# Graph network on one core: the work between two layers, with masked sums placed earlier, turned tiles read in PSUM, and one exponential in place of four

**Trace summary.** One profiled execution on the slowest core, in us unless ns is written; L12 is line 12 of the kernel. 1 busy time (PEld: TensorE's weight loads), 2 busy tenths in 40 slices (PEclk: granted clock), 3 DMA queues, 4 the chain that ended last, 5 costly groups with the idle time before them and its releaser, 6 DMA issues. The chain is left out here.

```text
span 3491.4 us, 44851 instructions
## 1 busy us (share of the span) xinstructions
PE 2120.5 (61%) x11023; PEld 1607.1 (46%) x11023; DVE 2834.2 (81%) x8912; ACT 1653.6 (47%) x5452; POOL 2295.5 (66%) x2371
## 2 busy tenths in 40 slices
PE   6746876777777377777656666663544444444442
PEld 1125665666666266666445555553333333333331
DVE  8966796999999778888869999998676776777675
ACT  0015776666666378888736666665111111111111
POOL 7777777665565177777367556550777777777774
PEclk7768897888888688888867788776666666666665
DMA  3149855555555255665433333331211111111110
GB/s 62 26 106 279 242 173 146 141 144 145 146 138 141 84 159 174 181 177 172 148 81 102 106 102 96 105 102 43 57 48 45 48 49 45 45 48 49 46 40 21
DMA packets 413495, 372.10 MB, mean 107 GB/s; under 512 B 259419, under 2 KB 265807, under 8 KB 413237
## 3 DMA queue, kind: packets, MB, share of 16 engines
q1 hardware_dynamic: 335501, 295.73, 28.1%
q0 software_dynamic: 75520, 73.10, 10.8%
q10 hardware_dynamic: 2216, 0.42, 0.1%
HBM read 206.51 MB, written 167.29 MB: 107 GB/s over the span
## 5 line engine op out<-in xcount | busy, mean ns | idle before, releaser
L551 POOL DMA_INDIRECT T<-rows,rowL x784 | 747.8, 954 | 246.3 <-issue 236.8
L551 POOL DMA_INDIRECT T<-x_and_rows,src_i x392 | 379.9, 969 | 226.3 <-issue 116.4
L551 POOL DMA_INDIRECT T<-rows,rowF x392 | 374.5, 955 | 228.4 <-PE psT L693 116.6
L551 POOL DMA_INDIRECT x<-in_x,dst_i x392 | 393.0, 1003 | 136.2 <-issue 131.9
L554 POOL DMA_INDIRECT out<-yout,out_i x392 | 390.4, 996 | 127.6 <-issue 118.5
L739 PE MATMUL psKV<-wkv,fT 128*128 128x128 f32 x2352 | 394.6, 318 | 0.0
L739 PEld LDWEIGHTS psKV<-wkv,fT 128*128 128x128 f32 x2352 | 333.6, 219 | 84.5 <-issue 84.5
L1302 DVE SCALAR_TENSOR_TENSOR XS<-XS,cont,V 128x64 f32<-128x64 f32 x1173 | 334.9, 286 | 38.6
L1336 DVE SCALAR_TENSOR_TENSOR acc<-acc,ex,prod 128x64 f32<-128x64 f32 x1173 | 334.2, 285 | 37.3 <-issue 0.3
L712 PE MATMUL psX<-ident,XS 128*128 128x128 f32 x588 | 134.0, 372 | 323.7 <-DVE XS L1302 323.7
L724 PE MATMUL psQ<-wq,xT 128*128 128x128 f32 x1568 | 323.9, 372 | 7.1 <-ACT xT L919 7.1
(11 more groups left out here) (308 smaller groups left out, 5657.5 us busy)
## 6 DMA issues: line engine op xcount, KB each, us to landing
acc_rows<-acc SPq DMA_DIRECT2D x196, 256.0 KB, 2.4
rows<-yout SPq DMA_DIRECT2D x147, 256.0 KB
V<-rows SPq DMA_DIRECT2D x147, 256.0 KB, 3.3
rows<-nval SPq DMA_DIRECT2D x96, 256.0 KB, 2.9
S<-rows SPq DMA_DIRECT2D x96, 256.0 KB, 3.9
T<-in_edge_attr SPq DMA_DIRECT2D x81, 256.0 KB
T<-in_edge_attr SPq DMA_DIRECT2D x66, 224.0 KB
T<-rows,rowL POOLq DMA_INDIRECT x784
```

The lines of the kernel that those rows point to most:

```text
L551: nc.gpsimd.indirect_dma_start(tile, None, table, bass.IndirectOffsetOnAxis(index, 0)).then_inc(semaphore, 16)
```

**Timings so far.**

| what | value |
|---|---|
| median of 3 runs (lowest, highest) | 3498.35 us (3494.84, 3518.4) |
| the profiled execution's own time | 3493.34 us |
| its span | 3491.4 us |
| busy: PE, DVE, ACT, POOL | 61%, 81%, 47%, 66% |
| rescaling tile 65 or 68 x 128 on VectorE, each (copy from PSUM, subtract, multiply) | 0.29 us |
| scan of such a tile; exponential of one | 0.42 us; 0.31 us |
| mask or reduction over all columns, 1 head; 4 heads | 0.57 us; 1.79 us |
| r_f fetch, from issue to the operation it released, last layer | 2.67 us |
| layer 1 in mid-course: one chunk; one node_final on ScalarE | 9.9 us; 2.75 us |
| the same: from a store of sums to the next node_final's start | 9.4 us |
| median landing of a 256 KB load S<-rows, which feeds node_final | 3.9 us |

**Task.**

```
alpha = sum(q[dst] * (k[src] + e)) / sqrt(64)       # 4 heads of 16 in the last layer, no e
amax  = segment_max(alpha, dst); p = exp(alpha - amax[dst])
agg   = segment_sum(p / segment_sum(p, dst)[dst] * (v[src] + e), dst)
x     = relu(agg + x @ Ws + bs); x = layer_norm(x)  # next layer's input
```

**Modification.** The copies and masked reductions of the partition ends move into a function `partition_ends`, called at the top of the iteration behind the last chunk (`g == hi`), ahead of that iteration's row statistics. The wait for the fetched row r_f moves from VectorE to TensorE, ahead of the fourth turn alone. The four copies of turned tiles out of PSUM are dropped; the operations read PSUM. The two steps of rescaling (four differences) are formed together and get one exponential of 68 x 512. Some waits between independent operations go. In layer 1, `node_final` of block b runs one chunk earlier.

```diff
+def partition_ends(l):
+    ...
+    copy(rm[:, 0:D]..., final_m...); copy(rm[:, D:RL], final_m)
+    copy(ra[:, 0:D], acc[:, last % 3, C - 1, :]); copy(ra[:, D:RL], S[...])
+    link(tt(masked[:, 0:H, :], M[:, 0:H, 1:COLS + 1], ended, ALU.mult))
+    link(rsum(rmF[:, D:RL], masked[:, 0:H, :], AX.X))
+    copy(rmF[:, 0:D]..., rmF[:, D:RL]...)
+    link(tt(masked[:, 0:H, :], S[:, 0:H, 1:COLS + 1], ended, ALU.mult))
+    link(rsum(rf[:, D:RL], masked[:, 0:H, :], AX.X))
+    e0 = P if d else 0
+    nc.vector.memset(cG[:, e0:e0 + 1], NEVER)
+    nc.vector.memset(cA[:, e0:e0 + 1], 0.0).then_inc(by_vector.sem, 1)
...
 for g in range(lo - AHEAD, hi + back):
+    if g == hi:
+        partition_ends(l)
...
 # TensorE
 for j, t in enumerate((rm, ra, rmF, rf)):
+    if j == 3:
+        pe.wait_ge(lead_in, 16 * (l + 1))
     ins = nc.tensor.transpose(psT[0:RL, j * P:(j + 1) * P], t[:, 0:RL], ident[:, :])
...
 # ScalarE
-act.wait_ge(by_vector.sem, by_vector.at("w_ready", l))
-link(activation(e1, d1, ACT.Exp, scale=SCALE)); activation(e2, d2, ACT.Exp, ...)
-act.wait_ge(by_vector.sem, by_vector.at("m_ready", l))
-link(activation(e1, d1, ...)); activation(e2, d2, ...)
+act.wait_ge(by_vector.sem, by_vector.at("difs_ready", l))
+activation(c_exp[0:RL, :], c_dif[0:RL, :], ACT.Exp, scale=SCALE)
...
-if l == 1 and 0 <= g - lo < BLOCKS:
-    node_final(g - lo)
+if l == 1 and 0 <= g - lo + 1 < BLOCKS:
+    node_final(g - lo + 1)
...
 # VectorE, behind the last iteration
-(the copies and masked reductions above, each linked to the next)
-for j, k in enumerate(("m", "a", "mF", "f")):
-    link(copy(c[k], psT[0:RL, j * P:(j + 1) * P]))
-link(memset(cG...)); link(memset(cA...))
-link(scan(g1, wp, m)); link(tt(t, g0, wp)); link(tt(d1, t, g1)); tt(d2, m, g1)
-(wait) link(tt(t, e2, a)); link(scan(cA, e1, t)); link(tt(a, g0, cp)); link(tt(t, a, mF))
-link(tt(d1, a, t)); tt(d2, mF, t)
-(wait) link(tt(a, cA, e1)); link(tt(m, f, e2)); tt(t, a, m)
+link(scan(along(g1), along(wp), along(in_m), NEVER, ALU.add, ALU.max))
+tt(low, g0, wp, ALU.add); tt(here_a, g0, cp, ALU.add); tt(dif_own, in_m, g1, ALU.subtract)
+tt(dif_old, low, g1, ALU.subtract); link(tt(top, here_a, in_mF, ALU.max))
+tt(dif_run, here_a, top, ALU.subtract); tt(dif_lead, in_mF, top, ALU.subtract)
+dve.wait_ge(by_scalar.sem, by_scalar.at("chain_exp", l))
+link(tt(low, exp_own, in_a, ALU.mult)); scan(cA, exp_old, low)
+tt(new, in_f, exp_lead, ALU.mult); link(tt(top, cA, exp_run, ALU.mult)); tt(tot, top, new, ALU.add)
```

More of the change, by code:

```diff
@@ L250, in gnn_kernel @@
         rm, ra, rmF, rf = (sb("r_" + s, [P, R]) for s in ("m", "a", "mF", "f"))
-        ctile = {s: fT[0:R, 0, i * P:(i + 1) * P] for i, s in enumerate(("m", "mF", "f", "d1", "d2", "e1", "e2", "t"))}
-        ctile["a"] = sb("c_a", [R, P])[:, :]
+        c_dif, c_exp = fT[0:R, 0, 0:4 * P], fT[0:R, 0, 4 * P:8 * P]
+        c_low, c_here, c_top, c_new, c_tot = (fT[0:R, 1, 2 * (P + 1) + i * P:2 * (P + 1) + (i + 1) * P] for i in range(5))
+        c_fix = sb("c_fix", [R, P])
         cG, cA, cR = fT[0:R, 1, 0:P + 1], fT[0:R, 1, P + 1:2 * P + 2], sb("cR", [D, P + 1])
@@ L314, in gnn_kernel @@
         lead_in, fix_out, c_link = sem("lead_in"), sem("fix_out"), sem("c_link")
-        by_vector = Chain(sem("chain_vector"), ("ends_ready", "w_ready", "m_ready", "tot_ready"),
+        by_vector = Chain(sem("chain_vector"), ("ends_ready", "difs_ready", "tot_ready"),
                           ((), (), ("f_z", "f_es"), ("f_agg", "f_aggTs")), ("f_cen", "fix_ready"), ("run_ready", "init_ready"))
         by_tensor = Chain(sem("chain_tensor"), ("ends_T", "tot_T"), ((), (), (), ("f_aggT", "f_wo")), (), ("fix_T", "init_T"))
-        by_scalar = Chain(sem("chain_scalar"), ("w_exp", "m_exp"), ((), (), ("f_ez", "f_ln"), ()), ("f_sq", "f_lv", "f_rstd"), ())
+        by_scalar = Chain(sem("chain_scalar"), ("chain_exp",), ((), (), ("f_ez", "f_ln"), ()), ("f_sq", "f_lv", "f_rstd"), ())
         w_link, act_link = sem("w_link"), sem("act_link")
@@ L787, in _ @@
                     pe.wait_ge(by_vector.sem, by_vector.at("tot_ready", l))
-                    nc.tensor.transpose(psQ[:, 0:RL], ctile["t"][0:RL, :], ident[0:RL, 0:RL]).then_inc(by_tensor.sem, 1)
+                    nc.tensor.transpose(psQ[:, 0:RL], c_tot[0:RL, :], ident[0:RL, 0:RL]).then_inc(by_tensor.sem, 1)
                     if l == 3:
@@ L1038, in _ @@
                             square(g)
-                    act.wait_ge(by_vector.sem, by_vector.at("w_ready", l))
-                    link(nc.scalar.activation(ctile["e1"][0:RL, :], ctile["d1"][0:RL, :], ACT.Exp, scale=SCALE))
-                    nc.scalar.activation(ctile["e2"][0:RL, :], ctile["d2"][0:RL, :], ACT.Exp, scale=SCALE).then_inc(by_scalar.sem, 1)
-                    act.wait_ge(by_vector.sem, by_vector.at("m_ready", l))
-                    link(nc.scalar.activation(ctile["e1"][0:RL, :], ctile["d1"][0:RL, :], ACT.Exp, scale=SCALE))
-                    nc.scalar.activation(ctile["e2"][0:RL, :], ctile["d2"][0:RL, :], ACT.Exp, scale=SCALE).then_inc(by_scalar.sem, 1)
+                    act.wait_ge(by_vector.sem, by_vector.at("difs_ready", l))
+                    nc.scalar.activation(c_exp[0:RL, :], c_dif[0:RL, :], ACT.Exp, scale=SCALE).then_inc(by_scalar.sem, 1)
                     if l == 2:
@@ L1419, in last_sum @@
                     tt(RS[:, 0:C, :], t2[:, :, :], wide(sm[:, 5, :]), ALU.subtract).then_inc(cen_made.sem, 1)
+                def partition_ends(l):
+                    d, H, last = l % 2, head_count(l), (l + 1) * K - 1
+                    RL, hb = D + H, [P, H, D // H]
+                    final_m = M[:, 0:H, COLS:COLS + 1].rearrange("p h o -> p (h o)")
+                    ended = leadend[d][:, :].unsqueeze(1).broadcast_to([P, H, COLS])
+                    copy(rm[:, 0:D].rearrange("p (h f) -> p h f", h=H), final_m.unsqueeze(2).broadcast_to(hb))
+                    copy(rm[:, D:RL], final_m)
+                    copy(ra[:, 0:D], acc[:, last % 3, C - 1, :])
+                    copy(ra[:, D:RL], S[:, 0:H, COLS:COLS + 1].rearrange("p h o -> p (h o)"))
+                    link(tt(masked[:, 0:H, :], M[:, 0:H, 1:COLS + 1], ended, ALU.mult))
+                    link(rsum(rmF[:, D:RL], masked[:, 0:H, :], AX.X))
+                    copy(rmF[:, 0:D].rearrange("p (h f) -> p h f", h=H), rmF[:, D:RL].unsqueeze(2).broadcast_to(hb))
+                    link(tt(masked[:, 0:H, :], S[:, 0:H, 1:COLS + 1], ended, ALU.mult))
[3 more added lines that the diff above has]
+                    nc.vector.memset(cA[:, e0:e0 + 1], 0.0).then_inc(by_vector.sem, 1)
                 for l in range(4):
@@ L1465, in _ @@
                             last_sum(g)
-                    last = hi - 1
                     hb = [P, H, F]
[L1471 to L1483, removed]
                     dve.wait_ge(by_tensor.sem, by_tensor.at("ends_T", l))
-                    c = {k: v[0:RL, :] for k, v in ctile.items()}
-                    for j, k in enumerate(("m", "a", "mF", "f")):
-                        link(copy(c[k], psT[0:RL, j * P:(j + 1) * P]))
+                    in_m, in_a, in_mF, in_f = (psT[0:RL, j * P:(j + 1) * P] for j in range(4))
+                    low, here_a, top, new, tot = (t[0:RL, :] for t in (c_low, c_here, c_top, c_new, c_tot))
+                    dif_old, dif_own, dif_run, dif_lead = (c_dif[0:RL, j * P:(j + 1) * P] for j in range(4))
+                    exp_old, exp_own, exp_run, exp_lead = (c_exp[0:RL, j * P:(j + 1) * P] for j in range(4))
                     def along(t):
@@ L1491, in _ @@
                     e0 = P if d else 0
-                    link(nc.vector.memset(cG[:, e0:e0 + 1], NEVER))
-                    link(nc.vector.memset(cA[:, e0:e0 + 1], 0.0))
                     prior, here = (slice(1, P + 1), slice(0, P)) if d else (slice(0, P), slice(1, P + 1))
                     g0, g1, wp, cp = cG[0:RL, prior], cG[0:RL, here], wpen[d][0:RL, :], cpen[d][0:RL, :]
-                    link(scan(along(g1), along(wp), along(c["m"]), NEVER, ALU.add, ALU.max))
-                    link(tt(c["t"], g0, wp, ALU.add))
@@ new lines, in _ @@
+                    tt(low, g0, wp, ALU.add).then_inc(c_link, 1); low_made = mark()
+                    tt(here_a, g0, cp, ALU.add).then_inc(c_link, 1); here_made = mark()
+                    tt(dif_own, in_m, g1, ALU.subtract)
+                    need(low_made)
+                    tt(dif_old, low, g1, ALU.subtract)
+                    need(here_made)
+                    link(tt(top, here_a, in_mF, ALU.max))
+                    tt(dif_run, here_a, top, ALU.subtract)
+                    tt(dif_lead, in_mF, top, ALU.subtract).then_inc(by_vector.sem, 1)
@@ new lines, in _ @@
+                    dve.wait_ge(by_scalar.sem, by_scalar.at("chain_exp", l))
+                    link(tt(low, exp_own, in_a, ALU.mult))
+                    scan(along(cA[0:RL, here]), along(exp_old), along(low), 0.0, ALU.mult, ALU.add).then_inc(c_link, 1); run_made = mark()
```

(11 more changed lines are left out.)

**Estimate beforehand.** The prediction took the serial stretches after the four layers, where VectorE, TensorE and ScalarE hand over while GpSimd waits, as what counts. Its terms, 6.9 + 4.3 + 4.0 - 0.7, save about 14 us: 3484 us, range 3476 to 3495.

**Outcome.** Run time stayed within half a per cent, down by 0.48%.

With the change the kernel takes 3482.32 us (median of 20 runs, 3473.14 to 3503.46), the kernel before 3496.41 us (20 runs; the 3498.35 us from which the forecast was counted was the median of the first three of them). The ratio is 0.9952, 95% interval 0.9935 to 0.9968: about 17 us or 0.5% faster, 11 to 23 us by the interval. The profiled execution spans 3482.8 us against 3491.4.

What follows compares the result with a forecast made beforehand.

Steps and rivals of the forecast that it cites:

- Only the stretches between layers matter, one for one.: Serial stretches after each of four layers, some 12 of every 850 us: cuts there shorten the kernel one for one.
- The masked sums fit into idle time of VectorE, and after layer 1 the fetched row ends last.: After layer 1: masked sums fit VectorE's idle 3.48 us; scan starts when r_f lands, near 1746.1 instead of 1752.13, 6.0 us.
- After layer 0 the masked sums push the row statistics back by 2.6 us and leave 3.4; after layer 2, 3.1.: After layer 0 VectorE's gap is only 0.63 us, so statistics come 2.6 us later, gain 3.4; layer 2 similar, 3.1.
- After layer 3 the placement hurts.: After layer 3: four heads' masked sums, about 8.4 us, delay the last eight output scatters 7.8 us; scan loses 1.6.
- Scan to joined sums, 5.8 us becoming 4.9.: After each layer, one wait for ScalarE and one pair of exponentials fall away: 0.9 us saved each time.
- node_final one chunk earlier might stall ScalarE in every chunk (3509 us).: Layer 1: ScalarE waits for its load, half a microsecond in 49 chunks, 25 us; doubted; slower by over 1%: chance 0.02.
- The total.: Whole kernel: about 14 us saved, 3484 us, 0.4% faster; chance of within 1%: 0.96.

**Why the time fell, and where the prediction held and missed.**

The kernel is 14 us faster between the medians, about 17 by the ratio 0.9952 (0.9935 to 0.9968). The main cause is the shorter dependent chain between the layers: no copies out of PSUM, one pass through ScalarE instead of two, fewer waits, and the wait for the fetched row moved off VectorE. With the masked sums and node_final (ScalarE's 2.75 us pass over a block of nodes, once a chunk in layer 1) both put back where they were, and only these left, the four stretches between layers still fell from 130.1 to 114.1 us, 16.0 of the 19.1 us that the whole change took from them. Put back singly, the copies cost 5.3 us and the second pass through ScalarE 4.8. The rest of the 16 us (dropped waits, memsets, the moved wait) was never put back alone; its share is read from the timelines.

- **Only the stretches between layers matter, one for one.** Held. The layers themselves took the same within scatter (layer 2: 653.2 and 653.4 us, layer 3: 990.9 and 991.0), and the four stretches fell from 22.8, 24.1, 33.5 and 49.8 us to 17.2, 16.6, 28.5 and 48.7. Forecast were gains of 4.3, 6.9, 4.0 and a loss of 0.7; measured were gains of 5.6, 7.5, 5.0 and 1.1.
- **The masked sums fit into idle time of VectorE, and after layer 1 the fetched row ends last.** Held, in mechanism and size: the first scan moved from 12.2 to 6.3 us behind the last store, 5.9 us where 6.0 were forecast. With node_final put back alone it started at 6.0 us, so node_final's move isn't needed for this gain. Of the gain, 2.0 us are 1.3 of copies, 0.2 of memsets and 0.5 of waits; the rest is the idle time, most of it 2.1 us in which ScalarE was still busy with node_final. The prediction looked at node_final only as a risk inside the layer and missed that its move can remove these 2.1 us too. The two moves are substitutes: alone, node_final's is worth 2.0 us there and that of the masked sums 4.2; each beside the other, -0.3 and 1.8.
- **After layer 0 the masked sums push the row statistics back by 2.6 us and leave 3.4; after layer 2, 3.1.** Right in kind, somewhat mis-sized: the statistics came 2.2 us later and the scan 4.0 us sooner, after layer 2 3.4 us. The moved block took 2.9 us instead of 3.4, as waits in it were dropped. With the masked sums alone put back, the scans came 2.0 and 1.4 us later.
- **After layer 3 the placement hurts.** Right. With the masked sums alone put back, this stretch took 44.5 us instead of 48.7. The output scatters and behind them the fetch of the row wait for 7.8 us of masked sums over four heads; in the old place these were done over 8 us before the row landed. The loss of the scan was mis-sized: 1.6 us forecast, 0.6 measured. The masked sums took 7.8 us where 8.4 were counted, so the tile that the scatters send came 7.0 us later and not 7.8, the fetch 4.7 and not 5.6, and the scan followed the fetch after 3.0 us and not 3.2. The net of the placement over all four stretches, beside the rest of the change, is 1.0 us: 5.2 gained, 4.2 lost.
- **Scan to joined sums, 5.8 us becoming 4.9.** The reason given, one wait for ScalarE and one pair of exponentials less, was right and worth 0.95 us where 0.9 were forecast. The dropped waits between independent VectorE operations were left out of the sum, and they are worth 0.64 us more: the chain took 4.25 us. An operation that needn't wait for the one in front starts 0.20 us after it, one that must 0.32 us. With the two passes through ScalarE put back it took 5.20 us, against 5.84 in the kernel before. This is the largest miss, 0.7 us four times.
- **node_final one chunk earlier might stall ScalarE in every chunk (3509 us).** It did not: layer 1 took 531.1 to 535.4 us in four traces with the move and 531.3 to 534.3 in three without.
- **The total.** 3484 us forecast, 3482.32 measured. That they are this close is partly luck. The forecast takes 14.5 us from 3498.35 us, a median of three runs that lay 1.9 us above that of twenty, and the stretches gained 19.1 us. The mis-sized terms (the chain by 0.7 us four times, the loss after layer 3 by 1.0, the first scans after layers 0 and 2 by 0.6 and 0.3) make up the difference of the stretches. The interval of the timing, 11 to 23 us, holds both 14.5 and 19.1 and can't tell them apart; single executions scatter by 24 us in the part up to the last store of layer 0 alone.

**What to carry to other kernels.**

In a stretch that is one dependent chain across engines, count links as well as busy time: the copies, the second pass through ScalarE and the waits between operations that don't depend on each other made up most of 16 of 19 us, while moving 3 us of work into idle time, beside them, netted 1 us over the four layers. When two changes fill the same idle time, undo them singly and together, or each looks worthless or decisive by turns. Before moving work ahead of something, follow what that something releases: the same move gained 1.4 to 2.0 us after three layers and lost 4.2 after the fourth, where eight output scatters and a fetch stood in the queue behind it. When single executions scatter more than the gain, measure the stretches between two fixed events; where nothing was changed in them, theirs agreed within about 0.1 us from trace to trace.

**What the runs showed of the hardware.**

- **On small tiles a wait for the VectorE operation in front costs 0.12 us.** For tiles of 65 x 128 f32, start to start is 0.32 us with the wait and 0.20 without, while both are listed at 0.28 to 0.29: without the wait the next operation starts before the one in front is listed as over. The Trainium skill, "VectorE: DVE Perf Modes", section "The DRAIN you can't avoid", reports eight copies that took the same time with and without a semaphore after each, and says also that a next operation that isn't held starts earlier. The traces here agree with the second and not with the first, and the measurement decides.
- **Reading these tiles in PSUM was no slower than in SBUF.** Subtractions with one input in PSUM took 0.28 us, those with both in SBUF 0.28 to 0.29. The chain from the first scan to the joined sums took 4.25 us, and 4.27 with the turned tiles first copied to SBUF. The Trainium skill, "VectorE: DVE Perf Modes", section "The TRN2 errata", lists a larger fixed cost for PSUM sources than for SBUF sources (120 against 58 cycles); no trace here shows such a difference.
- **A VectorE multiply of two SBUF tiles holds up an indirect DMA of GpSimd that starts during it, a reduction doesn't.** With the masked sums beside the scatters, a scatter that otherwise takes 0.98 us took 2.63 and 2.15 us when it started during one of the two multiplies of 1.79 us (1.87 and 2.40 in the kernel before), and 0.98 during the reductions of the same length. All four held scatters ended 0.85 to 0.86 us after the multiply did. Shorter multiplies do the same to the gathers within the layers: in the kernel before, eight of them started during the 0.69 us multiply RS<-t,sm and took up to 1.45 us. In the other order nothing shows: in the kernel before a multiply of 128 x 512 that started 0.4 us into a scatter (3442.10, the scatter at 3441.70) took 0.69 us, as it does elsewhere, and the scatter 0.98. The Trainium skill, "SBUF — State Buffer", section "SBUF: two separate sides", describes a port pair that VectorE with two SBUF inputs and GpSimd take in turn, each for a whole instruction. The traces agree in which operations collide and that the scatter waits for the end of the multiply; that a scatter which started first would hold the multiply, they don't show.
